# Causal attention in 32-row groups with two float32r parts, and a chunk's phases interleaved with its neighbours'

## The diff under test

The parts become two float32r numbers instead of three bf16 ones. Three combinations of them fill a 32-row group, four heads stand in one 128-row tile, and the spreads become 8 products of two matmuls each. The maxima come in two parts, spread by the turning matmul over the four row groups, so that their subtraction is a matmul over 32 rows instead of 128. Units are issued in pairs, from two row groups. The first sequence's maxima keep six banks; the second's take three, and the exponentials take the other three, so that the second sequence's maxima and the first one's exponentials are issued together. The value steps of the first sequence stand between the exponential units of the second, and those of the second between the maxima units of the next chunk. The context is copied out of its banks (`keep_context`), the sums are moved from the copy (`move_sums`), and DVE's division (`finish`) comes after the next chunk's norm. The six steps of the next front (`ahead`) now begin with the second sequence's exponentials. The first chunk is outside the loop. Setup rounds the five selection matrices and an identity to float32r.

```diff
-    G, J, W = 8, 2, 64
-    PART_K = (0, 0, 1, 0, 2, 1)
-    PART_Q = (0, 1, 0, 2, 0, 1)
-    RING = 6
+    G, J, W = 4, 4, 32
+    PART_K = (0, 0, 1)
+    PART_Q = (0, 1, 0)
+    RING = 3
...
-    FRONT_AT = {1: 0, 3: 1, 6: 2, 9: 3, 11: 4, 15: 5}
+    SQUARE_AT = UNITS + 3
+    SUMS_AT = UNITS + 6
+    VALUES = H // 2
...
+        kparts = [st.sbuf(f"kpart{i}", [P, C]) for i in range(2)]
+        qparts = [st.sbuf(f"qpart{i}", [P, C]) for i in range(2)]
+        kpad, qpad = (st.sbuf(n, [P, G, C]) for n in ("kpad", "qpad"))
...
+        ctx = [st.sbuf(f"ctx{e}", [P, C]) for e in range(2)]
...
+        def unit(n):
+            return (0, n // J * 2, 2, n % J) if n < BIG else (1, 0, G, n % J)
+
+        def max_bank(n):
+            return n % (2 * RING) if n < UNITS else n % RING
+
+        def turn_bank(b):
+            return bank[RING + b * (UNITS + 1) % RING]
+
+        def exp_bank(n):
+            return bank[RING + (n + 1 + n // UNITS) % RING]
...
+                    for i, (part, rest) in enumerate(((kparts[0], ke), (qparts[0], qc))):
+                        act.wait_ge(rest_ready, c * 4 + i + 1)
+                        nc.scalar.activation(real(part[:, :]), rest[:, :], ACT.Copy).then_inc(part_ready, 1)
 
                 def spreads(c):
 
-                    act.wait_ge(v_ready, c + 1)
-                    v = bank[5][:, :].rearrange("p (t h d) -> p t h d", t=TPC, h=H)
-                    for quad in range(QUADS):
-                        at = quad % 2 * QUAD
-                        op = nc.scalar.activation(heads_v[:, :, quad, :, at:at + HD],
...
-                    op.then_inc(v_copied, 1)
                     for i in range(SPREADS):
                         act.wait_ge(pad_ps, c * SPREADS + i + 1)
                         dst = kpad if i < G else qpad
-                        nc.scalar.activation(dst[:, i % G, :], bank[i % SPREAD_RING][:, :], ACT.Copy).then_inc(pad_ready, 1)
-
-                def chunk(c, last):
+                        nc.scalar.activation(real(dst[:, i % G, :]), bank[i % SPREAD_RING][:, :], ACT.Copy).then_inc(pad_ready, 1)
+
+                def keep_context(c):
+                    act.wait_ge(ctx_ready, c + 1)
+                    if not (isinstance(c, int) and c == 0):
+                        act.wait_ge(done, c)
+                    for e in range(2):
+                        nc.scalar.activation(ctx[e][:, :], bank[6 + e][:, :], ACT.Copy).then_inc(ctx_copied, 1)
+
+                def move_sums(c):
+                    act.wait_ge(ctx_copied, (c + 1) * 2)
+                    for quad in range(QUADS):
+                        op = nc.scalar.activation(rsum[quad_rows(quad), :], ctx[quad % 2][quad_rows(quad ^ 1), :], ACT.Copy)
+                    op.then_inc(rsum_ready, 1)
+
+                def chunk(c, first, last):
                     for u in range(ALL):
                         if u % UNITS == 0:
                             b = u // UNITS
+                            if b and not first:
+                                keep_context(c - 1)
                             act.wait_ge(negT_ps, c * SEQ + b + 1)
-                            nc.scalar.activation(negT[0:3 * H, b * S:(b + 1) * S], bank[6 + b][0:3 * H, 0:S],
+                            nc.scalar.activation(real(negT[:, b * S:(b + 1) * S]), turn_bank(b)[:, 0:S],
                                                  ACT.Copy).then_inc(negT_ready, 1)
+                            if b:
+                                act.wait_ge(v_ready, c + 1)
+                                v = bank[2][:, :].rearrange("p (t h d) -> p t h d", t=TPC, h=H)
+                                for quad in range(QUADS):
+                                    at = quad % 2 * QUAD
+                                    op = nc.scalar.activation(heads_v[:, :, quad, :, at:at + HD],
+                                                              v[:, :, quad * PER:(quad + 1) * PER, :], ACT.Copy)
+                                op.then_inc(v_copied, 1)
                         act.wait_ge(scoreT_ready, c * ALL + u + 1)
-                        nc.scalar.activation(probs[u // UNITS][:, u % UNITS, :], bank[u % RING][:, :],
+                        nc.scalar.activation(probs[u // UNITS][:, u % UNITS, :], exp_bank(u)[:, :],
...
                                              ACT.Exp).then_inc(exp_done, 1)
+                        if u == SQUARE_AT and not last:
+                            norm_act_square(nc, act, ns, c + 2, cen[:, :], sq[:, :])
+                        if u == SUMS_AT and not first:
+                            move_sums(c - 1)
                     if not last:
                         front(c + 1)
-                    act.wait_ge(ctx_ready, c + 1)
-                    for quad in range(QUADS):
-                        op = nc.scalar.activation(rsum[quad_rows(quad), :], bank[6 + quad % 2][quad_rows(quad ^ 1), :],
...
                         spreads(c + 1)
 
+                norm_act_square(nc, act, ns, 1, cen[:, :], sq[:, :])
...
+                def normalize(c):
+
                     norm_dve_centre(nc, dve, ns, c + 1, chunk_at(x, c), bank[0][:, :], cen[:, :])
                     norm_dve_vareps(nc, dve, ns, c + 1, bank[1][:, :], vareps[:, :], 1e-5)
+                    if not (isinstance(c, int) and c == 0):
+                        dve.wait_ge(v_ready, c)
                     norm_dve_scale(nc, dve, ns, c + 1, cen[:, :], 1.0, bank[0][:, :], n_[:, :])
+
...
+                def finish(c):
+                    ch = Chain(dve, finish_step, c, 2)
                     dve.wait_ge(rsum_ready, c + 1)
                     ch.wait(ch.mark(nc.vector.reciprocal(rsum[:, :], rsum[:, :])))
                     for quad in range(QUADS):
                         rows = quad_rows(quad)
-                        op = nc.vector.tensor_tensor(rsum[rows, :], bank[6 + quad % 2][rows, :], rsum[rows, :], ALU.mult)
+                        op = nc.vector.tensor_tensor(rsum[rows, :], ctx[quad % 2][rows, :], rsum[rows, :], ALU.mult)
                     ch.wait(ch.mark(op))
                     xs = chunk_at(x, c)
                     nc.vector.tensor_tensor(xs, xs, rsum[:, :], ALU.add).then_inc(done, 1)
                     ch.close()
...
+
+                        two = slice(2 * b, 2 * b + 2)
+                        dve.wait_ge(max_done, c * ALL + (b + 1) * UNITS)
+                        most = mx[:, two, :].rearrange("p t (g j) -> p t g j", j=J)
+                        ch.wait(ch.mark(split_high(nc, most, negs[:, two, :, :, 0])))
+                        nc.vector.tensor_tensor(real(negs[:, two, :, :, 1]), most, negs[:, two, :, :, 0],
+                                                ALU.subtract).then_inc(neg_ready, 1)
+
+                    maxima(0)
+                    maxima(1)
+                    if not last:
+                        normalize(c + 1)
+                    if not first:
+                        finish(c - 1)
+                    if not last:
+                        front(c + 1)
...
                 def spreads(c):
 
+                    if not (isinstance(c, int) and c == 0):
+                        pe.wait_ge(exp_done, c * ALL)
+                    for i in range(SPREADS):
+                        sel, parts = (selk_r, kparts) if i < G else (selq_r, qparts)
+                        if i % G == 0:
+                            pe.wait_ge(rest_ready, c * 4 + 3 + i // G)
+                        if i >= SPREAD_RING:
+                            pe.wait_ge(pad_ready, c * SPREADS + i - SPREAD_RING + 1)
+                        for part in range(2):
+                            mm = nc.tensor.matmul(bank[i % SPREAD_RING][:, :], real(sel[part][:, i % G, :]),
+                                                  real(parts[part][:, :]), start=part == 0, stop=part == 1)
+                        mm.then_inc(pad_ps, 1)
+
+                def values(c, n):
+                    b, m = divmod(n, VALUES)
+                    if m == 0:
+                        pe.wait_ge(masked, c * ALL + (b + 1) * UNITS)
+                    if n == 0:
+                        pe.wait_ge(v_copied, c + 1)
+                        if not (isinstance(c, int) and c == 0):
+                            pe.wait_ge(ctx_copied, c * 2)
+                    i, e = divmod(m, 2)
+                    begin, final = b == 0 and i == 0, b == SEQ - 1 and i == PER - 1
+                    for half in range(2):
+                        quad = 2 * half + e
+                        g, j = divmod(quad * PER + i, J)
+                        nc.tensor.matmul(bank[6 + e][half * 2 * QUAD:(half + 1) * 2 * QUAD, b * S:(b + 1) * S],
+                                         vm[:, 2 * b, quad, i * 2 * QUAD:(i + 1) * 2 * QUAD],
+                                         probs[b][:, (g // 2) * J + j, (g % 2) * S:(g % 2 + 1) * S],
+                                         start=begin, stop=False)
...
+                    for half in range(2):
+                        quad = 2 * half + e
 ```

(181 more changed lines are left out.)

199 lines of the change are left out of this document (61 added, 138 removed).

## The computation

```python
q_c_norm = _rms_norm(q_c, q_norm_w)
q = jnp.concatenate([q_c_norm, q_r], axis=-1)
k_c_norm = _rms_norm(k_c, k_norm_w)
k = jnp.concatenate([k_c_norm, k_r], axis=-1)
scores = jnp.einsum('bhqd,bhkd->bhqk', q, k) * scale
causal = jnp.triu(jnp.full((t, t), -jnp.inf, dtype=scores.dtype), k=1)
attn = jax.nn.softmax(scores + causal, axis=-1)
ctx = jnp.einsum('bhqk,bhkd->bhqd', attn, v_c)
out = jnp.einsum('bhtd,od->bhto', ctx, W_O)
```

## Where the time went without the edit

| what | us |
|---|---|
| time, median of 3 | 6196.86 |
| profiled execution's own time | 6205.73 |
| its span | 6204.0 |
| mean granted clock of TensorE | 0.887 of full |
| the stage's first and last score matmul (L1078, L1107), start | 1496.4, 2495.0 |
| a middle chunk, score start to score start | 65.4 |

### One profiled run, no edit

The page is one execution under the profiler, slowest core; times in us unless marked ns, Lnnn a source line. Parts: engine busy times, 40 slices in busy tenths (PEclk is TensorE's granted clock), DMA queues, the critical chain, the costliest instruction groups (busy, mean ns, idle before and its releaser), DMA issues. The chain is left out here.

```text
span 6204.0 us, 69725 instructions
## 1 busy us (share of the span) xinstructions
PE 5210.1 (84%) x22604; PEld 2979.1 (48%) x22652; DVE 3734.1 (60%) x7639; ACT 2449.3 (39%) x4187; POOL 1013.6 (16%) x1443
## 2 busy tenths in 40 slices
PE   7989898987888888669896987956678999997998
PEld 4544454454444444536554544532345555553554
DVE  5656565654545545431598888978954444555766
ACT  4656565622444444224352543512233443432221
POOL 2222222212121221201121221200011000000000
PEclk8989898978999999679797987967788999998999
DMA  1000000000000000000100001010000000000000
GB/s 48 1 1 1 1 1 1 1 1 4 0 0 0 0 0 0 31 2 0 32 15 24 19 13 30 15 37 25 16 10 10 0 0 0 0 0 12 0 0 27
DMA packets 88119, 58.53 MB, mean 9 GB/s; under 512 B 77936, under 2 KB 78320, under 8 KB 87024
## 3 DMA queue, kind: packets, MB, share of 16 engines
q1 hardware_dynamic: 87920, 56.15, 3.0%
HBM read 34.61 MB, written 21.50 MB: 9 GB/s over the span
## 5 line engine op out<-in xcount | busy, mean ns | idle before, releaser
L1775 PE MATMUL l1e_ps<-l1e_hg,l1f_w 128*128 128x512 f32 x1152 | 517.1, 592 | 0.0
L1704 ACT ACTIVATE l1e_hg<-l1e_ps,l1f_w 128x512 f32<-128x512 f32 x576 | 378.1, 689 | 39.5 <-PE l1e_ps L213 31.7
L1693 POOL TENSOR_TENSOR x<-x,l1e_wy 128x512 f32<-128x512 f32 x144 | 219.9, 1527 | 1006.8 <-DVE l1e_wy L1738 932.1
L1775 PEld LDWEIGHTS l1e_ps<-l1e_hg,l1f_w 128*128 128x128 f32 x1152 | 218.5, 190 | 220.8 <-issue 208.7
L211 PE MATMUL l1e_ps<-l1e_n_high,l1f_w_high 128*128 128x512 f32 x576 | 252.7, 439 | 76.1 <-DVE l1e_n_rest L1722 51.6
L517 POOL TENSOR_TENSOR l0a_ga<-l0a_ga,l0a_y 128x512 f32<-128x512 f32 x128 | 169.2, 1322 | 797.8 <-ACT l0a_ga L430 659.2
L2570 PE MATMUL l3a_ps<-l3a_qe,l3a_key 128*128 128x512 f32 x512 | 264.9, 599 | 16.5 <-ACT l3a_negT L2394 16.5
L979 DVE TENSOR_REDUCE l1a_mx<-l1a_ps 128x2 f32<-128x512 f32 (+1 forms) x384 | 232.3, 678 | 73.6 <-PE l1a_ps L1083 73.6
L360 PE MATMUL l0a_ps<-l0a_y,l0a_w 128*128 128x512 f32 x512 | 240.4, 615 | 17.4 <-ACT l0a_h L426 14.2
L2397 ACT ACTIVATE l3a_probs<-l3a_ps 128x512 f32<-128x512 f32 x256 | 152.8, 597 | 208.1 <-PE l3a_ps L2573 208.1
L1738 DVE SCALAR_TENSOR_TENSOR l1e_wy<-l1e_ps,l1f_w,l1e_gs 128x512 f32<-128x512 f32 x128 | 95.6, 747 | 230.2 <-PE l1e_ps L1775 222.1
(11 more groups left out here) (524 smaller groups left out, 11824.0 us busy)
## 6 DMA issues: line engine op xcount, KB each, us to landing
x<-in_x SPq DMA_DIRECT2D x1, 4096.0 KB, 12.1
l2a_v_scratch<-l2p_v SPq DMA_DIRECT2D x16, 256.0 KB, 2.3
l2a_q_scratch<-l2p_q SPq DMA_DIRECT2D x16, 256.0 KB, 2.5
l2a_k_scratch<-l2p_k SPq DMA_DIRECT2D x16, 256.0 KB, 3.2
l2o_o<-l2a_o_scratch SPq DMA_DIRECT2D x16, 256.0 KB, 3.2
out_xt<-x SPq DMA_DIRECT2D x1, 4096.0 KB, 11.1
l0a_w<-in_l_attention SPq DMA_DIRECT2D x1, 3098.0 KB, 10.0
l2r_k<-l2a_k_scratch SPq DMA_DIRECT2D x96, 32.0 KB, 1.8
```

The lines of the kernel that those rows point to most:

```text
L1693: nc.gpsimd.tensor_tensor(xs, xs, wy[:, n % 2, :], ALU.add).then_inc(summed, 1)
L1704: nc.scalar.activation(hg[:, n % 2, j, :], bank[j][:, :], ACT.Gelu_apprx_tanh, bias=b1[:, e, j:j + 1]).then_inc(hg_ready, 1)
L1775: mm = nc.tensor.matmul(bank[4 + n % 2][:, :], w2[:, e, j, :], hg[:, n % 2, j, :], start=j == 0, stop=j == FT - 1)
```

## On the chip

New time over old: 1.0102, so slower.

The changed kernel takes 6268.0 us (median of 4 runs, 6250.52 to 6274.9) beside 6201.66 us for the kernel before. The ratio is 1.0102, with a 95% interval of 1.0077 to 1.0126: slower by 1%, where 3% faster was forecast. The extra time lies in the attention stage. From the last spread copy of its first chunk to the end of its division the stage takes 1090.8 us (1490.2 to 2581.0) instead of 1019.4 (1496.3 to 2515.7), and it starts 6 us earlier.

A forecast was written before the change was run, and what follows sets the result against it. The prediction took the attention stage as bound by a chain, not a full engine: 8, 1.3, 10.5, 4, 11 and 18 make 53 us a chunk, 188 us less over 15 chunks; forecast 6010 us, range 5915 to 6110.

The forecast's parts named there:

- the norm and projections taken as hidden under the exponentials: Next chunk's norm, 8.5 us from first matmul to projections, was to leave the chunk's end and run during the exponentials.
- The sum of a chunk: All stretches of a new middle attention chunk added up: 53 us, 12.5 us less than before, in 15 chunks.
- Second exponentials: ACT's exponentials of a chunk's second sequence, with context copies, sums and value copies between them: 11 us.
- End of the joint part and second turn: Close of the stretch pairing second-sequence maxima with first-sequence exponentials, then turning the second maxima: 4 us.
- First maxima and turn: Row maxima of a chunk's first sequence on DVE, 8 us, then the turning of them, 1.3 us.
- The ring of three banks: Three banks instead of six make DVE and ACT alternate with PE: about 2.1 us a pair instead of 1.2.
- The tail: Everything in a chunk after its exponentials, up to the end of the next chunk's spreads: 18 us instead of 37.6.
- The shorter spreads: 48 bf16 spread matmuls become 16 and 16 copies become 8: 12.7 us to about 5.5 a chunk.
- The last chunk: The final attention chunk, outside the 15 that gain, was to lose 6 us.
- The gain ahead of the first chunk: The constants and first spreads, before the attention chunks, were to gain about 8 us.
- the losing side: Slower case: 27 us of unoverlapped row-group matmuls, exposed handovers, lower PE clock; about 68 us a chunk, 6240 us; chance 0.06.

## Afterwards

### Why the prediction was wrong

The main cause is PE's clock. In the changed kernel the mean granted clock of a middle chunk is 0.77 of full (stretches at each of the two levels, 1.2 and 2.4 GHz), where it was 0.95. The two longest waits of ACT (3.10 and 4.36 us) are spent on matmuls of which all, or most, run at the lower level. Adding zero-adding matmuls where PE waits, and taking nothing away, brought the clock of most chunks to 1.00 and the kernel from 6268.0 to 6149.6 us, which is also less than the 6201.7 of the kernel before; a chunk went from 68.3 to 58.6 us, and to 62.8 us in a chunk of that same execution in which the clock fell again. The forecast's sum priced all of PE's work at the full clock. That, and the norm and projections taken as hidden under the exponentials, are the steps that failed.

- **The sum of a chunk, 53 us forecast.** It measured 68.0 us, and 58.6 us with the clock held up. So about 9.4 us of the 15 missed are the clock, and about 5.6 are terms that were too small even at full clock. Over 15 chunks the 15 us are some 225 us, which is most of the 258 between 6010 and 6268. Another 7 us are in the starting point: a chunk before took 64.9 us, not 65.4.
- **Second exponentials, forecast 11 us: 20.5 us measured, 14.4 at full clock. This is the term that failed most.** The forecast took the norm and the projections as lying "under" the exponentials. They stand in the same engine's program, between the pairs, so ACT waits while PE does them: 3.10 us behind the variance and a pair's scores, 4.36 us behind the projections and a pair's scores. Of the 9.5 us missed, 6.1 went when the clock was held up (the mean takes 1.91 us at the lower clock, 1.12 before), and 3.4 stayed.
- **End of the joint part and second turn, forecast 4 us:** 6.0 measured, all of it at 0.50, and 3.6 at full clock.
- **First maxima and turn, forecast 8 and 1.3 us:** 9.3 and 2.6, at full clock. PE is the one that ends last there, since each value step (0.80 us from its start to that of the next pair) stands between a pair of units and the next.
- **The ring of three banks, forecast 10.5 us for the joint part:** 10.7 measured, right. PE waits in each pair, as expected; what was not foreseen is what comes behind. The clock falls at the end of this part, where PE is busy for 8.56 of 10.80 us; with the added matmuls it is busy for 11.75 of 11.80 and the clock stays.
- **The tail, forecast 18 us instead of 37.6:** 18.8 measured, 16.9 at full clock. Right as a sum; its spreads took 7.2 us instead of the 5.5 forecast. Putting the norm and the projections back behind the exponentials made the kernel slower still, 6379.96 us, 7.8 us a chunk. So the move was a net gain. Its size isn't shown: in that run DVE came to the norm 2.8 us late, behind the division, and the clock was lower too.
- **The shorter spreads.** They were real: with the new parts in the old order they took 7.0 us instead of 12.2. But that kernel took 6192.0 us, no change (0.9979 to 1.0002), since its maxima and exponentials, in which the clock had been 0.88 to 1.00, then ran at 0.50 to 0.55 and took 5.5 us longer. The parts alone are enough to lose much of the clock (a mean of 0.74 over ten chunks); the waits of the new order aren't needed for it.
- **The last chunk, forecast 6 us longer:** from its last spread copy to the end of the division it took 63.4 us instead of 46.3, 17 us longer. Its values of the second sequence have no next chunk to stand in, and the context is copied before it is divided; its mean clock was 0.76 instead of 0.91. The gain ahead of the first chunk was 6 us, close to the 8 forecast.

The prediction did name the losing side: ring handovers exposed and PE at its lower clock while it waits, 68 us a chunk and 6240 us. It came out at 68.3 us a chunk and 6268. Naming the clock was right, and the mistake was to hold it at a chance of 0.06; that the figure fits so well is in part luck. That sum had 27 us for 192 unoverlapped row-group matmuls at 0.14 us each, where eight of them took 0.59 us at the full clock, 0.07 each. And it had the clock low during the ring's waits, where it was 0.97; it fell behind them. The profile of before gave a warning that wasn't read: its maxima, in which PE waits for DVE, already ran at 0.88 and its spreads at 0.90.

The Trainium skill, "TensorE: Matmul & The Clock Gate", Part 1, gives the same two levels and says that activity of PE releases the lower one. The runs agree with the levels (the changed kernel has stretches at 0.50 and at 1.00 of full) and, in the changed kernel, with added activity keeping the clock up. They don't agree that being busy, as the profile counts it, suffices: with three added matmuls behind each pair of maxima units, in the old order, PE showed 25.94 of 26.00 us busy and remained at 0.50. There the measurement decides.

What in the new parts makes the clock fall in the old order stays open. It isn't the narrow rows of the maxima's subtraction alone: over 128 rows again, the clock was 0.70 and the kernel took 6412.7 us, and in 64-row groups the kernel before kept 0.97. In the changed kernel the wide form raised the clock from 0.78 to 0.84 (6238.96 us), so there it may have a share. The scores in 32-row groups, the four-byte type and the emptier spread stretch (PE busy for 7.45 of 12.00 us, 11.53 of 12.20 before) were not told apart. In the old order the clock falls 1.6 us behind the first score that follows that spread stretch; this points at the stretch, but no run tested it.

### What to carry to other kernels

Taking work off PE, or giving it another shape, can cost the clock of the work that stays, so a forecast that lowers PE's share needs a second sum with the matmuls on the chain at the lower clock, and a real chance for it. Steps put "under" another engine's work are only hidden if they don't stand in the program of the engine that feeds it; count them in full between its issues. Where a chain is bound by waits, compare granted clock stretch by stretch before counting instructions, and try matmuls that do nothing in PE's waits as a probe.

### What the runs showed of the hardware that was not expected

- Extra matmuls can make a kernel faster: 6268.0 to 6149.6 us. Matmuls on zeros of 128x128 instead of 128x64, put behind a wait of 4.13 us in a stretch that was at the lower clock anyway, only made it longer: 26 us of maxima instead of 14.
- The busy time that the profile shows for PE does not say which level is granted: 8.56 of 10.80 us busy at 0.97, and 25.94 of 26.00 at 0.50.
- Weight loads of the 32-row float32r matmuls took 184 ns (median) where the 64-row bf16 ones took 94, though they have half the rows. A pair of maxima units took 0.75 us (1562.38 to 1563.13), against 0.65 us before.
